# A recommendation tower on one core: pair products of tiles 2 and 3 moved in two parts, and the steps after gram 2 in another order

## The chip, the core and the metric

The kernel runs on one core of one Trainium2 chip. The metric is the device time of one execution in microseconds (us). The kernel before was timed in three runs: 116.17, 116.74 and 117.13 us, median 116.74 us.

## What is computed

A DLRM-style tower over a batch of 512 samples. Each sample has a dense vector of 128 numbers and 26 ids, one for each of 26 embedding tables. The core of the reference:

```python
e = jnp.stack([tbl_0[ids[:, 0]], ..., tbl_25[ids[:, 25]]], axis=1)      # 512 x 26 x 128
sd = jnp.einsum('bfd,bd->bf', e, dense)                                  # 26 products with the dense vector
ss = jnp.einsum('bfd,bgd->bfg', e, e)                                    # all pairs of embeddings
z = jnp.concatenate([dense, sd, ss[:, iu, ju]], axis=1)                  # pairs above the diagonal
h = jnp.concatenate([z, dense], axis=1)                                  # 607 columns
h = jnp.maximum(h @ W_top1 + b_top1, 0.0)                                # 512 columns
h = jnp.maximum(h @ W_top2 + b_top2, 0.0)                                # 256 columns
y = h @ W_top3                                                           # 1 column
```

## The kernel before

**Tiles and steps.** The batch is cut into four tiles of 128 samples (tiles 0 to 3). Each sample has 27 vectors ("slots"): the dense one, 8 from small tables, 18 from large ones. The small tables' vectors are made by one-hot matmuls for all samples (step `hot`). The large tables' vectors are gathered by GpSimd (POOL), 18 indirect DMAs of 128 rows for each tile (L383; for tile 3 L391), always one after the other. TensorE (PE) transposes gathered rows (step `turn`, L436), and ScalarE (ACT) or VectorE (DVE) copies them from PSUM into `vec` (L303). A turn handles 4 gathers or fewer. For tiles 0 to 2 it is 4, 4, 4, 4 and 2. For tile 3 the turns are 15 to 21, with 4, 4, 1, 1, 4, 2 and 2 gathers. Gathers 0 to 8 of tile 3 (turns 15 to 17) bring samples 0 to 63 of the tile, gathers 9 to 13 (turns 18, 19) bring samples 64 to 95 and half of what samples 96 to 127 need, and gathers 14 to 17 (turns 20, 21) complete samples 96 to 127.

**Pair products.** Step `gram` t, first, end computes the products of units first to end - 1 of tile t; a unit is 32 samples (L461). Two PSUM slots alternate, and ACT and DVE each copy half of a unit into `gram_sb` (L334) and add 1 to `act_pairs` and `dve_pairs`. Features lie on partitions in `gram_sb`; the first layer needs pairs on partitions. DMAs do that change: `move_pairs` (L312) copies four blocks of pairs (0, 1, 2, 3; of 128, 128, 100 and 100 rows) from `gram_sb` to `pair` (L321). For tiles 0 and 1 the SyncE queue (SP) issues all four. For tiles 2 and 3 SP issues blocks 0 and 2, and ACT issues blocks 1 and 3 (step `pairs`). Each waits until all four units of the tile are copied (L314, L315).

**Layers.** `dense` j starts the sums of the first layer with the dense part (L477), and `mlp1` j adds the four blocks of pairs in the order 0, 1, 2, 3 (L487), each after a wait for its own block. ACT and DVE apply bias and relu (L626, L722). `mlp2` j is the second layer (L512) with ACT and DVE behind it (L633, L730). `mlp3` 0 is the last layer of tiles 0 to 2 together, `mlp3` 1 that of tile 3 (L531). `warm` n is n matmuls on zeros, into a bank that nobody reads (L549). Then SP stores `y`.

**What sets the order.** The list `ORDER` (L136) holds the steps, and PE, ACT and DVE each run their share of every step in that order, each engine strictly in its own order. Waits are on semaphores. So a step that waits on one engine holds up everything behind it on that engine. POOL and SP have their own programs: POOL runs the gathers, and SP first the loads of tables and weights, then the moves of pairs of tiles 0, 1, 2 and 3, then the store.

Of the kernel before, what the change touches and what calls it, by code (L numbers as in the profile page):

```python
# [63 lines left out]
UNITS = 4  # L64
UNIT = P // UNITS
# [3 lines left out]
BLOCKS = [(0, 0, 16, 18, SIDE), (1, 0, 16, 10, 18), (2, 0, 10, 0, 10), (3, 16, SIDE, 16, SIDE)]  # L69
# [3 lines left out]
def block_rows(block):  # L73
    _, left, left_end, right, right_end = block
    return (left_end - left) * (right_end - right)
# [7 lines left out]
HALF = P // 2  # L83
JOBS = [(t * P, P) for t in range(TILES)]
LAST_JOB = len(JOBS) - 1
SP_BLOCKS = [BLOCKS] * 2 + [[BLOCKS[0], BLOCKS[2]]] * 2
ACT_BLOCKS = [[]] * 2 + [[BLOCKS[1], BLOCKS[3]]] * 2

H1, H2 = 512, 256
H1_TILES, H2_TILES = H1 // P, H2 // P  # L90
# [35 lines left out]
def turns_before(end_sample):  # L126
# [11 lines left out]
    ("hot", 3), ("pad", 29), ("turn", 2), ("hot", 4), ("pad", 30), ("turn", 3), ("hot", 5), ("pad", 31), ("turn", 4),  # L138
    ("hot", 6), ("turn", 5), ("hot", 7), ("turn", 6), ("turn", 7), ("gram", 0, 0, 4), ("turn", 8), ("turn", 9),
    ("dense", 0), ("gram", 1, 0, 4), ("mlp1", 0), ("turn", 10), ("hot", 8), ("dense", 1), ("mlp2", 0), ("turn", 11),  # L140
    ("mlp1", 1), ("hot", 9), ("turn", 12), ("turn", 13), ("mlp2", 1), ("turn", 14), ("gram", 2, 0, 4), ("pairs", 2),
    ("turn", 15), ("turn", 16), ("turn", 17), ("dense", 2), ("gram", 3, 0, 2), ("mlp1", 2), ("turn", 18), ("turn", 19),
    ("mlp2", 2), ("gram", 3, 2, 3), ("turn", 20), ("turn", 21), ("dense", 3), ("gram", 3, 3, 4), ("pairs", 3),
    ("mlp3", 0), ("warm", 10), ("mlp1", 3), ("mlp2", 3), ("mlp3", 1),
]


# [16 lines left out]
def build(nc, dense_t, ids, ids_pick, row_table, hot_tables, w1_pairs, w1_dense, w2, w3, b1, b2, ident, y):  # L164
    with ExitStack() as ctx:  # L165
        def sb(name, shape, dt):
            return ctx.enter_context(nc.sbuf_tensor(name, shape, dt))

        def psum(name, shape, dt=F32):
            return ctx.enter_context(nc.psum_tensor(name, shape, dt))  # L170

        def sem(name):
            return ctx.enter_context(nc.semaphore(name))
# [12 lines left out]
        gram_sb = sb("gram_sb", [SIDE, 2, SIDE, P], F32)  # L186
        pair = sb("pair", [P, 2, CHUNKS, P], F32)
        warm = sb("warm", [P, BATCH], BF16)
# [17 lines left out]
        turn_ps = psum("turn_ps", [P, 2, 512])  # L206
        hot_ps = psum("hot_ps", [P, 2, BATCH])
# [15 lines left out]
        pairs_in = [{block: sem(f"pairs_in{j}_{block[0]}") for block in BLOCKS} for j in range(len(JOBS))]  # L223
# [17 lines left out]
        act_pairs = sem("act_pairs")  # L241
        dve_pairs = sem("dve_pairs")
# [7 lines left out]
        dve_h2 = sem("dve_h2")  # L250
# [53 lines left out]
                        turn_ps[:, at % 2, 0:n * b].rearrange("d (n b) -> d b n", b=b))  # L304

        def pairs_moved(engine, j, chunk):
            engine.wait_ge(pairs_in[j][BLOCKS[chunk]], 16)

        def pair_rows(j, c):
            return pair[0:block_rows(BLOCKS[c]), j % 2, c, :]  # L310

        def move_pairs(engine, j, blocks):  # L312

            engine.wait_ge(act_pairs, UNITS * (j + 1))  # L314
            engine.wait_ge(dve_pairs, UNITS * (j + 1))  # L315
            if j >= 2:

                engine.wait_ge(h1_high_done, j - 1)
            for block in blocks:
                c, left, left_end, right, right_end = block  # L320
                engine.dma_start(pair_rows(j, c), gram_sb[left:left_end, j % 2, right:right_end, :]  # L321
                                 ).then_inc(pairs_in[j][block], 16)

        def gram_first(t, u, half):

# [14 lines left out]
        block = ctx.enter_context(nc.Block())  # L340

        @block.sync
        def _(sp):

            sp.dma_start(ids_sb[:, :, :], ids).then_inc(ids_in, 16)
            for i in range(N_HOT):
                if i >= TABLE_RING:

                    sp.wait_ge(hot_done, i - TABLE_RING + 1)
                    sp.wait_ge(rest1_ready, HALVES * (i - TABLE_RING + 1))  # L350
                sp.dma_start(table[:, i % TABLE_RING, :], hot_tables[i].rearrange("(p c) d -> p (c d)", c=HOT_CHUNKS)
                             ).then_inc(table_in[i], 16)
                if i == 1:
                    sp.dma_start(ident_sb[:, :], ident).then_inc(ident_in, 16)
                if i == 2:
                    sp.dma_start(dense_sb[:, :], dense_t).then_inc(dense_in, 16)
                    sp.dma_start(w1d[:, :, :], w1_dense).then_inc(w1d_in, 16)
                if i == 3:
                    sp.dma_start(w1p[:, :, :], w1_pairs).then_inc(w1p_in, 16)
                    sp.dma_start(w2_sb[:, :, :], w2.rearrange("(c p) m -> p c m", p=P)).then_inc(mlp_in, 16)  # L360
                if i == 4:
                    sp.dma_start(small[:, 0:H2_TILES], w3).then_inc(mlp_in, 16)
                    sp.dma_start(small[:, H2_TILES:H2_TILES + H1_TILES], b1).then_inc(mlp_in, 16)
                    sp.dma_start(small[:, H2_TILES + H1_TILES:], b2).then_inc(mlp_in, 16)

            for j in range(len(JOBS)):
                move_pairs(sp, j, SP_BLOCKS[j])

            sp.wait_ge(y_set, len(RESULTS))
            sp.dma_start(y, y_sb[:, :]).then_inc(y_stored, 16)  # L370
            sp.wait_ge(y_stored, 16)
# [25 lines left out]
        def _(pe):  # L397
# [173 lines left out]
        @block.scalar  # L571
        def _(act):
            act.dma_start(ids_pick_sb, ids_pick).then_inc(ids_pick_in, 16)

            def spread(i):
                act.wait_ge(ids_spread, i + 1)
                act.copy(hot_ids_f[:, i, :], spread_ids(i)).then_inc(ids_cast, 1)

            act.wait_ge(warm_set, 1)
            act.activation(y_sb[0:1, 0:1], warm[0:1, 0:1], ACT.Identity)  # L580
            act.wait_ge(ids_pick_in, 16)
            act.wait_ge(spread_cleared, 2)
            for first, end in ((0, FIRST_SPREADS), (FIRST_SPREADS, N_HOT)):
                act.copy(pick_h[0:N_HOT + 1, first:end, :], pick_sb[:, first:end, :]).then_inc(picks_set, 1)
            for i in range(6):
                spread(i)

            def pad(n):
                act.copy(vec[:, :, n], warm[:, :]).then_inc(pad_set, 1)

            def hot(k):
                i, (first, end) = HOT_STEPS[k]
                act.wait_ge(hot_done, k + 1)
                act.copy(vec[:, first:end, 1 + i], hot_part(k)).then_inc(hot_out, 1)  # L594

            def turn(at):
                if not dve_turns(at):
                    act.wait_ge(turn_done, at + 1)
                    turn_copy(act.copy, at).then_inc(act_turned, 1)

            def gram(t, first, end):
                for u in range(first, end):
                    act.wait_ge(gram_done, t * UNITS + u + 1)
                    if t >= 2 and u == 0:

                        for c in range(CHUNKS):
                            pairs_moved(act, t - 2, c)
                    for j in (0, 1):
                        last = gram_copy(act.copy, t, u, j)
                    last.then_inc(act_pairs, 1)  # L610

            def pairs(j):
                move_pairs(act, j, ACT_BLOCKS[j])

            def keep_warm(n):
                pass

            def mlp1(j):
                act.wait_ge(h1_low_done, j + 1)
                if j == 0:  # L620
                    act.wait_ge(mlp_in, 64)
                if j >= 2:

                    act.wait_ge(h2_high_done, j - 1)
                for m in (0, 1):
                    act.activation(h1_kept(j, m), h1_tile(j, m), ACT.Relu, bias=b1_sb[:, m:m + 1]).then_inc(act_h1, 1)  # L626

            def dense(j):
                pass

            def mlp2(j):
                act.wait_ge(h2_low_done, j + 1)
                act.activation(h2_kept(j, 0), h2_tile(j, 0), ACT.Relu, bias=b2_sb[:, 0:1]).then_inc(act_h2, 1)  # L633

            def mlp3(p):
                act.wait_ge(mlp3_done, p + 1)
                first, end = result_samples(p)
                act.copy(y_sb[:, first:end], y_row(p)).then_inc(y_set, 1)  # L638

            steps = {"hot": hot, "spread": spread, "turn": turn, "gram": gram, "pairs": pairs,  # L640
                     "dense": dense, "mlp1": mlp1, "mlp2": mlp2, "mlp3": mlp3,
                     "warm": keep_warm, "pad": pad}
            for name, *args in ORDER:
                steps[name](*args)
# [156 lines left out]
```

## Time and profile before

| quantity | value |
|---|---|
| median of three runs | 116.74 us (116.17 to 117.13) |
| the profiled execution, its own time | 117.09 us |
| its span, first to last instruction | 115.3 us |
| PE busy | 104.6 us, 91% of the span |
| POOL busy | 71.4 us, 62% |
| DVE busy, ACT busy | 56.0 us, 43.6 us |
| mean granted TensorE clock | 0.970 of full speed |

Times of the trace count from the span's start. The profiled execution's own time is 1.79 us longer than its span. Busy time of PE is modelled from its matmuls; a stretch in which it is busy need not be one in which it runs at full speed, and the granted clock says which of its two levels (1.2 and 2.4 GHz) it had.

### The profile page before, as it was taken

The numbers are of one execution on the slowest core, as the hardware profiler recorded it, in microseconds if no ns is written. First come the engines' busy times: TensorE is split into PE (matmuls) and PEld (weight loads), VectorE is DVE, ScalarE is ACT, GpSimd is POOL, SyncE is SP. The second block draws the span as 40 slices with busy tenths as digits, with TensorE's granted clock in tenths as the row PEclk, the third lists the DMA queues.
The fourth block names the chain that finished last, engine by engine and source line by source line (L and its number), as shares of the span: only waits on it lengthen the run. The fifth ranks groups of instructions, "written<-read, shape, count | busy, mean of one in ns | idle before, by whom it ended". The sixth has DMA issues, their size and how long they took to land.

```text
span 115.3 us, 2635 instructions
## 1 busy us (share of the span) xinstructions
PE 104.6 (91%) x1079; PEld 77.5 (67%) x1079; DVE 56.0 (49%) x153; ACT 43.6 (38%) x89; POOL 71.4 (62%) x76
## 2 busy tenths in 40 slices
PE   5699999999999999966999999999725999999993
PEld 2144454545454699956999999978615999973990
DVE  3599999995959592450632030134701133350021
ACT  5742608171726273871534212144510122241021
POOL 0787777777868777677677777777767763000000
PEclk9999999999999999999999999999995589999999
DMA  2996899472727221125326212112253211003200
GB/s 60 346 349 229 247 366 379 112 233 60 215 58 218 56 70 50 46 63 110 74 61 131 61 51 67 47 46 65 54 89 94 64 46 46 6 0 45 36 0 1
DMA packets 7199, 12.52 MB, mean 109 GB/s; under 512 B 2154, under 2 KB 4618, under 8 KB 7060
## 3 DMA queue, kind: packets, MB, share of 16 engines
q1 hardware_dynamic: 4358, 7.37, 20.5%
q0 software_dynamic: 2304, 4.72, 15.7%
q10 hardware_dynamic: 526, 0.27, 1.4%
q8 instruction: 8, 0.13, 0.5%
q14 instruction: 3, 0.02, 0.1%
HBM read 11.42 MB, written 0.00 MB: 99 GB/s over the span
## 4 chain that ended last, share of the span: by engine, by line
POOL 53%; PE 22%; issue 17%; DMA 5%; POOLq 1%; DVE 0%; ACT 0%
POOL rows L383 47%; PE h_ps L487 7%; POOL rows L391 6%; PE gram_ps L461 5%; PE hot_ps L512 3%; DMA rows<-row_table,last_ids 3%; PE h_ps L477 2%; PE turn_ps L549 2%; DMA ids_sb<-ids 2%; PE hot_ps L531 2%; PE turn_ps L436 1%; POOLq L165 1%; DVE h_sb L730 0%; ACT y_sb L638 0%; POOLq L390 0%
## 5 line engine op out<-in xcount | busy, mean ns | idle before, releaser
L383 POOL DMA_INDIRECT rows<-row_table,ids_sb x54 | 54.2, 1003 | 18.9 <-issue 16.2
L418 PE MATMUL hot_ps<-one_hot,rest 128*128 128x512 bf16 (+1 forms) x160 | 29.3, 336 | 0.0
L418 PEld LDWEIGHTS hot_ps<-one_hot,rest 128*128 128x128 bf16 x160 | 15.6, 98 | 12.1
L334 DVE COPY gram_sb<-gram_ps 26x208 f32<-26x208 f32 x32 | 11.9, 373 | 17.6 <-PE gram_ps L461 13.2
L391 POOL DMA_INDIRECT rows<-row_table,last_ids x18 | 17.0, 944 | 5.5 <-issue 5.5
L461 PE MATMUL gram_ps<-vec 128*64 128x52 f32 x512 | 18.3, 232 | 0.5 <-ACT vec L303 0.5
L461 PEld LDWEIGHTS gram_ps<-vec 128*64 128x64 f32 x512 | 17.2, 148 | 1.8 <-ACT vec L303 0.7
L594 ACT COPY vec<-hot_ps 128x512 f32<-128x512 f32 (+1 forms) x10 | 8.9, 892 | 24.7 <-PE hot_ps L418 24.7
L656 DVE TENSOR_SCALAR one_hot<-hot_ids_f 128x512 bf16<-128x512 f16 x64 | 14.8, 300 | 5.5 <-PE hot_ps L418 3.9
L436 PE MATMUL turn_ps<-ident_sb,rows 128*128 128x128 f32 x72 | 11.3, 279 | 6.0 <-DMA rows<-row_table,last_ids 4.2
L418 PE MATMUL hot_ps<-one_hot,table 128*128 128x512 bf16 (+1 forms) x80 | 15.5, 337 | 0.9 <-DMA table<-tbl 0.9
L334 ACT COPY gram_sb<-gram_ps 26x208 f32<-26x208 f32 x32 | 10.7, 333 | 14.8 <-PE gram_ps L461 12.8
L487 PE MATMUL h_ps<-pair,w1p 128*128 128x128 f32 (+1 forms) x128 | 15.3, 277 | 0.0
L487 PEld LDWEIGHTS h_ps<-pair,w1p 128*128 128x128 f32 (+1 forms) x128 | 14.6, 192 | 0.6 <-DMA pair<-gram_sb 0.4
L436 PEld LDWEIGHTS turn_ps<-ident_sb,rows 128*128 128x128 f32 x72 | 8.4, 141 | 7.8 <-DMA rows<-row_table,last_ids 4.7
L418 PEld LDWEIGHTS hot_ps<-one_hot,table 128*128 128x128 bf16 x80 | 7.7, 98 | 6.6 <-DMA table<-tbl 1.8
L303 ACT COPY vec<-turn_ps 128x512 f32<-128x512 f32 (+2 forms) x16 | 9.9, 627 | 5.0 <-PE turn_ps L436 5.0
L669 DVE TENSOR_TENSOR rest<-rest 128x512 bf16<-128x512 f32 x16 | 10.4, 688 | 0.0
L663 DVE TENSOR_TENSOR rest<-table 128x512 f32<-128x512 f32 x16 | 10.3, 680 | 0.0
L722 DVE TENSOR_SCALAR h_sb<-h_ps,small 128x128 f32<-128x128 f32 x8 | 2.4, 346 | 15.5 <-PE h_ps L487 15.5
L512 PE MATMUL hot_ps<-h_sb,w_sb 128*128 128x128 f32 x64 | 8.0, 278 | 0.1
L512 PEld LDWEIGHTS hot_ps<-h_sb,w_sb 128*128 128x128 f32 x64 | 7.4, 192 | 0.5 <-issue 0.5
(37 smaller groups left out, 47.9 us busy)
## 6 DMA issues: line engine op xcount, KB each, us to landing
table<-tbl SPq DMA_DIRECT2D x8, 512.0 KB, 4.0
w1p<-w_pairs SPq DMA_DIRECT2D x1, 1024.0 KB, 6.8
rows<-row_table,ids_sb POOLq DMA_INDIRECT x54, 3.0
w1d<-w_dense SPq DMA_DIRECT2D x1, 512.0 KB
w_sb<-w SPq DMA_DIRECT2D x1, 512.0 KB, 8.3
pair<-gram_sb SPq DMA_DIRECT2D x6, 64.0 KB, 2.6
pair<-gram_sb SPq DMA_DIRECT2D x6, 50.0 KB
rows<-row_table,last_ids POOLq DMA_INDIRECT x18, 2.6
```

The costliest lines, as they stand in the source:

```text
L303: return copy(vec[:, s:s + b, slot:slot + n], turn_ps[:, at % 2, 0:n * b].rearrange("d (n b) -> d b n", b=b))
L334: return copy(gram_sb[0:SIDE, t % 2, :, at:at + 2 * UNIT_GROUPS].rearrange("f r (g b) -> f r g b", b=2)[:, :, :, second], src)
L383: pool.indirect_dma_start(rows[:, t % ROWS_RING, n, :], None, row_table, bass.IndirectOffsetOnAxis(ids_sb[:, t, n:n + 1].bitcast(U32), 0), ...
L391: pool.indirect_dma_start(rows[:, t % ROWS_RING, n, :], None, row_table, bass.IndirectOffsetOnAxis(last_ids[:, n:n + 1].bitcast(U32), 0),) ...
L418: mm = pe.matmul(hot_part(k), high[:, c, :], one_hot[:, i % 2, c, first:end], start=(n == 0 and c == 0), stop=(n == 2 and c == HOT_CHUNKS ...
L436: mm = pe.transpose(turn_ps[:, at % 2, (n - first) * P:(n - first + 1) * P], rows[:, t % ROWS_RING, n, :], ident_sb[:, :])
L461: mm = pe.matmul(gram_ps[2 * QUAD * half:2 * QUAD * (half + 1), gram_slot(t, u), g * 2 * SIDE:(g + 1) * 2 * SIDE], vec[:, at:at + 2, :].re ...
L487: return pe.matmul(h1_tile(j, m), w1p[0:used, c, m * P:(m + 1) * P], pair_rows(j, c), start=False, stop=(c == CHUNKS - 1), skip_group_chec ...
L512: return pe.matmul(h2_tile(j, m), w2_sb[:, c, m * P:(m + 1) * P], h1_kept(j, c), start=(c == 0), stop=(c == H1_TILES - 1))
L656: dve.tensor_scalar(one_hot[:, i % 2, c, :], hot_ids_f[:, i, :], float(c), None, ALU.is_equal).then_inc(hot_ready, 1)
L663: dve.tensor_tensor(rest1[:, i % 2, part], whole, high_half(whole), ALU.subtract).then_inc(rest1_ready, 1)
L669: dve.tensor_tensor(rest2[:, i % 2, part], whole, high_half(whole), ALU.subtract).then_inc(rest2_ready, 1)
```

## The change

Three things are edited. The moves of pairs of tiles 2 and 3 are cut into two parts by samples: for tile 2 units 0 and 1 and then units 2 and 3, for tile 3 units 0 to 2 and then unit 3. The first part, of all four blocks, is issued by SP; the second part is issued by SP (blocks 0 and 2) and ACT (blocks 1 and 3) as before. A block has landed when both its parts have. The steps from turn 12 on stand in another order. And `warm` waits for the second layer of tile 2 and writes to a bank of `hot_ps`; there are 6, 2 and 4 such matmuls at three places where there were 10 at one.

```diff
-SP_BLOCKS = [BLOCKS] * 2 + [[BLOCKS[0], BLOCKS[2]]] * 2
-ACT_BLOCKS = [[]] * 2 + [[BLOCKS[1], BLOCKS[3]]] * 2
+SHARED = ([BLOCKS[0], BLOCKS[2]], [BLOCKS[1], BLOCKS[3]])
+MOVES = [
+    [(0, 4, BLOCKS, [])],
+    [(0, 4, BLOCKS, [])],
+    [(0, 2, BLOCKS, []), (2, 4, *SHARED)],
+    [(0, 3, BLOCKS, []), (3, 4, *SHARED)],
+]
...
-    ("turn", 15), ("turn", 16), ("turn", 17), ("dense", 2), ("gram", 3, 0, 2), ("mlp1", 2), ("turn", 18), ("turn", 19),
+    ("dense", 2), ("turn", 15), ("mlp1", 2), ("turn", 16), ("turn", 17), ("mlp2", 2), ("gram", 3, 0, 2), ("turn", 18),
...
-            engine.wait_ge(pairs_in[j][BLOCKS[chunk]], 16)
+            engine.wait_ge(pairs_in[j][BLOCKS[chunk]], 16 * len(MOVES[j]))
...
-        def move_pairs(engine, j, blocks):
-
-            engine.wait_ge(act_pairs, UNITS * (j + 1))
-            engine.wait_ge(dve_pairs, UNITS * (j + 1))
+        def move_pairs(engine, j, of):
+
             if j >= 2:
 
                 engine.wait_ge(h1_high_done, j - 1)
-            for block in blocks:
-                c, left, left_end, right, right_end = block
-                engine.dma_start(pair_rows(j, c), gram_sb[left:left_end, j % 2, right:right_end, :]
-                                 ).then_inc(pairs_in[j][block], 16)
+            for first, end, *of_engine in MOVES[j]:
+                for at, block in enumerate(of_engine[of]):
+                    if at == 0:
+                        engine.wait_ge(act_pairs, UNITS * j + end)
+                        engine.wait_ge(dve_pairs, UNITS * j + end)
+                    c, left, left_end, right, right_end = block
+                    engine.dma_start(pair_rows(j, c)[:, first * UNIT:end * UNIT],
+                                     gram_sb[left:left_end, j % 2, right:right_end, first * UNIT:end * UNIT]
+                                     ).then_inc(pairs_in[j][block], 16)
...
             def keep_warm(n):
-                warm_up(n, turn_ps[:, 0, :])
+                pe.wait_ge(dve_h2, LAST_JOB)
+                warm_up(n, hot_ps[:, 1, :])
```

PE's order from the first layer of tile 1 to the first layer of tile 2 before (`h_ps<-pair` is mlp1, `h_ps<-dense_sb` dense, `hot_ps<-h_sb,w_sb` mlp2, `turn_ps` a turn, `gram_ps` a gram; x counts matmuls as written, of which f32 ones take two rows of the trace for one):

```order
L487 MATMUL h_ps<-pair,w1p 128x128 x16
L418 MATMUL hot_ps<-one_hot,table 128x256 x8
L418 MATMUL hot_ps<-one_hot,rest 128x256 x16
L436 MATMUL turn_ps<-ident_sb,rows 128x128 x8
L512 MATMUL hot_ps<-h_sb,w_sb 128x128 x8
L436 MATMUL turn_ps<-ident_sb,rows 128x128 x2
L461 MATMUL gram_ps<-vec 64x52 x64
L436 MATMUL turn_ps<-ident_sb,rows 128x128 x9
L477 MATMUL h_ps<-dense_sb,w1d 128x128 x4
L461 MATMUL gram_ps<-vec 64x52 x32
L487 MATMUL h_ps<-pair,w1p 128x128 x16
```

The same stretch of PE in the changed kernel, up to the second layer of tile 2:

```order
L495 MATMUL h_ps<-pair,w1p 128x128 x16
L444 MATMUL turn_ps<-ident_sb,rows 128x128 x4
L426 MATMUL hot_ps<-one_hot,table 128x256 x8
L426 MATMUL hot_ps<-one_hot,rest 128x256 x16
L444 MATMUL turn_ps<-ident_sb,rows 128x128 x6
L469 MATMUL gram_ps<-vec 64x52 x64
L520 MATMUL hot_ps<-h_sb,w_sb 128x128 x8
L485 MATMUL h_ps<-dense_sb,w1d 128x128 x4
L444 MATMUL turn_ps<-ident_sb,rows 128x128 x4
L495 MATMUL h_ps<-pair,w1p 128x128 x16
L444 MATMUL turn_ps<-ident_sb,rows 128x128 x5
L520 MATMUL hot_ps<-h_sb,w_sb 128x128 x8
```

Turn 12 stands ahead of the last one-hot step, the second layer of tile 1 behind the products of tile 2, and the dense part and both layers of tile 2 ahead of the first products of tile 3; turns 16 and 17 stand between the two layers of tile 2.

PE's order in the last stretch before, from the first products of tile 3 (`hot_ps<-h_sb,small` is mlp3, `warm` the matmuls on zeros):

```order
L461 MATMUL gram_ps<-vec 64x52 x32
L487 MATMUL h_ps<-pair,w1p 128x128 x16
L436 MATMUL turn_ps<-ident_sb,rows 128x128 x5
L512 MATMUL hot_ps<-h_sb,w_sb 128x128 x8
L461 MATMUL gram_ps<-vec 64x52 x16
L436 MATMUL turn_ps<-ident_sb,rows 128x128 x4
L477 MATMUL h_ps<-dense_sb,w1d 128x128 x4
L461 MATMUL gram_ps<-vec 64x52 x16
L531 MATMUL hot_ps<-h_sb,small 1x384 x2
L549 MATMUL turn_ps<-warm 128x512 x10
L487 MATMUL h_ps<-pair,w1p 128x128 x16
```

And in the changed kernel:

```order
L469 MATMUL gram_ps<-vec 64x52 x32
L444 MATMUL turn_ps<-ident_sb,rows 128x128 x5
L485 MATMUL h_ps<-dense_sb,w1d 128x128 x4
L469 MATMUL gram_ps<-vec 64x52 x16
L557 MATMUL hot_ps<-warm 128x512 x6
L444 MATMUL turn_ps<-ident_sb,rows 128x128 x4
L557 MATMUL hot_ps<-warm 128x512 x2
L469 MATMUL gram_ps<-vec 64x52 x16
L539 MATMUL hot_ps<-h_sb,small 1x384 x2
L557 MATMUL hot_ps<-warm 128x512 x4
L495 MATMUL h_ps<-pair,w1p 128x128 x16
```

Between the first products of tile 3 and its last turns, both layers of tile 2 are gone and the dense part of tile 3 and six matmuls on zeros have come in; only two matmuls on zeros stand between the last turns and the last products.

SP's queue in the changed kernel, from the move of tile 2 on (before, this was two issues for tile 2 and two for tile 3, each pair behind one wait for all four units):

```order
L328 DMA pair<-gram_sb 128x1x64 [waits dve_pairs,act_pairs,h1_high_done]
L328 DMA pair<-gram_sb 128x1x64
L328 DMA pair<-gram_sb 100x1x64 x2
L328 DMA pair<-gram_sb 128x1x64 [waits dve_pairs,act_pairs]
L328 DMA pair<-gram_sb 100x1x64
L328 DMA pair<-gram_sb 128x1x96 [waits dve_pairs,act_pairs,h1_high_done]
L328 DMA pair<-gram_sb 128x1x96
L328 DMA pair<-gram_sb 100x1x96 x2
L328 DMA pair<-gram_sb 128x1x32 [waits dve_pairs,act_pairs]
L328 DMA pair<-gram_sb 100x1x32
```

Each of these two tiles now has four issues of the first part on SP ahead of the two of the second part.

## Rows read from the trace of the kernel before

**Rows 1.** The page: the span, and the granted clock in 40 slices of 2.88 us

```profile
span 115.3 us, 2635 instructions
PEclk9999999999999999999999999999995589999999
```

**Rows 2.** Timeline of PE: start us, busy us, work, [idle before it <- releaser]

```profile
75.31 2.02 PE L512 MATMUL hot_ps<-h_sb,w_sb 128*128 128x128 f32 x16
77.17 0.38 PE L436 MATMUL turn_ps<-ident_sb,rows 128*128 128x128 f32 x2
78.01 4.17 PE L461 MATMUL gram_ps<-vec 128*64 128x52 f32 x128 [0.46 <-ACT vec L303]
82.11 0.66 PE L436 MATMUL turn_ps<-ident_sb,rows 128*128 128x128 f32 x4
85.24 0.66 PE L436 MATMUL turn_ps<-ident_sb,rows 128*128 128x128 f32 x4 [2.47 <-DMA rows<-row_table,last_ids]
87.62 0.47 PE L436 MATMUL turn_ps<-ident_sb,rows 128*128 128x128 f32 x1 [1.73 <-DMA rows<-row_table,last_ids]
87.89 1.91 PE L477 MATMUL h_ps<-dense_sb,w1d 128*128 128x128 f32 x8
89.73 3.53 PE L461 MATMUL gram_ps<-vec 128*64 128x52 f32 x64
93.19 3.84 PE L487 MATMUL h_ps<-pair,w1p 128*128 128x128 f32 x32
96.87 0.71 PE L436 MATMUL turn_ps<-ident_sb,rows 128*128 128x128 f32 x5
97.42 1.95 PE L512 MATMUL hot_ps<-h_sb,w_sb 128*128 128x128 f32 x16
...
100.86 1.06 PE L477 MATMUL h_ps<-dense_sb,w1d 128*128 128x128 f32 x8
101.85 1.14 PE L461 MATMUL gram_ps<-vec 128*64 128x52 f32 x32
...
104.30 2.33 PE L549 MATMUL turn_ps<-warm 128*128 128x512 bf16 x10
106.58 3.84 PE L487 MATMUL h_ps<-pair,w1p 128*128 128x128 f32 x32
```

**Rows 3.** Chain of waits: start us, us, what (gather 8 of tile 3)

```profile
83.84 3.74 DMA rows<-row_table,last_ids
```

**Rows 4.** Timeline of POOL: last gather of tile 2, last gather of tile 3

```profile
72.60 0.94 POOL L383 DMA_INDIRECT rows<-row_table,ids_sb  x1 [0.30 <-issue]
...
95.08 0.94 POOL L391 DMA_INDIRECT rows<-row_table,last_ids  x1 [0.30 <-issue]
```

**Rows 5.** Gathered rows, 90 to 98 us: time from issue to landing

```profile
DMA to landing us min/median/max: 2.5/2.5/2.6
```

**Rows 6.** Timelines of ACT and DVE: copies of turn 14 and of products

```profile
77.58 0.37 ACT L303 COPY vec<-turn_ps 128x256 f32<-128x256 f32 x1 [0.30 <-PE turn_ps L436]
...
80.13 0.76 DVE L334 COPY gram_sb<-gram_ps 26x208 f32<-26x208 f32 x2 [0.17 <-issue]
...
82.22 0.76 DVE L334 COPY gram_sb<-gram_ps 26x208 f32<-26x208 f32 x2 [0.18 <-PE gram_ps L461]
...
103.03 0.76 DVE L334 COPY gram_sb<-gram_ps 26x208 f32<-26x208 f32 x2 [1.33 <-PE gram_ps L461]
```

**Rows 7.** Timeline of SP's queue: four moves of tile 1, issued back to back

```profile
59.04 3.06 SPq L321 DMA_DIRECT2D pair<-gram_sb  x4
```

**Rows 8.** Moves of pairs issued by SP (12 of them): time from issue to landing

```profile
DMA to landing us min/median/max: 2.5/2.6/2.7
```

**Rows 9.** Moves of pairs issued by ACT (4 of them): time from issue to landing

```profile
DMA to landing us min/median/max: 3.3/3.4/3.4
```

**Rows 10.** DMA issues: the smallest load that runs alone, KB and us to landing

```profile
ids_sb<-ids SPq DMA_DIRECT2D x1, 45.0 KB, 2.2
```

**Rows 11.** Stretch with PE idle: us, busy PE PEld DVE ACT POOL, granted clock, DMA share, GB/s

```profile
50.50:52.70 2.20, 0.48 (x4) 0.24 (x3) 0.68 (x2) 1.29 (x3) 1.59 (x3) 1.00 0.26 63
```

More of the change, by code:

```diff
@@ L140 @@
     ("dense", 0), ("gram", 1, 0, 4), ("mlp1", 0), ("turn", 10), ("hot", 8), ("dense", 1), ("mlp2", 0), ("turn", 11),
-    ("mlp1", 1), ("hot", 9), ("turn", 12), ("turn", 13), ("mlp2", 1), ("turn", 14), ("gram", 2, 0, 4), ("pairs", 2),
-    ("turn", 15), ("turn", 16), ("turn", 17), ("dense", 2), ("gram", 3, 0, 2), ("mlp1", 2), ("turn", 18), ("turn", 19),
-    ("mlp2", 2), ("gram", 3, 2, 3), ("turn", 20), ("turn", 21), ("dense", 3), ("gram", 3, 3, 4), ("pairs", 3),
-    ("mlp3", 0), ("warm", 10), ("mlp1", 3), ("mlp2", 3), ("mlp3", 1),
+    ("mlp1", 1), ("turn", 12), ("hot", 9), ("turn", 13), ("turn", 14), ("gram", 2, 0, 4), ("pairs", 2), ("mlp2", 1),
+    ("dense", 2), ("turn", 15), ("mlp1", 2), ("turn", 16), ("turn", 17), ("mlp2", 2), ("gram", 3, 0, 2), ("turn", 18),
+    ("turn", 19), ("dense", 3), ("gram", 3, 2, 3), ("warm", 6), ("turn", 20), ("turn", 21), ("warm", 2),
+    ("gram", 3, 3, 4), ("pairs", 3), ("mlp3", 0), ("warm", 4), ("mlp1", 3), ("mlp2", 3), ("mlp3", 1),
 ]
@@ L366, in _ @@
             for j in range(len(JOBS)):
-                move_pairs(sp, j, SP_BLOCKS[j])
+                move_pairs(sp, j, 0)
             sp.wait_ge(y_set, len(RESULTS))
@@ L612, in pairs @@
             def pairs(j):
-                move_pairs(act, j, ACT_BLOCKS[j])
+                move_pairs(act, j, 1)
             def keep_warm(n):
```

## Prediction

> **What bounds the kernel now.** I read the page first, for the span and the granted clock [rows 1], then the chain of waits from its end, then PE's timeline over the last 40 us [rows 2], then the timelines of POOL, ACT, DVE and SP. Up to 87.6 us the chain follows POOL's gathers: one about every 1.25 us, the last of them issued at 95.08 [rows 4] and landing 2.5 us later [rows 5], at 97.6. That time is fixed; the change touches no gather. From 87.6 us on the chain is PE alone, without a gap, and here lies the loss. The reader is to see in [rows 2] that PE first waits for gathers (2.47 us before turn 16, 1.73 us before turn 17), because turns 15 to 17 stand right behind gram 2, and only then does the work that it had ready: dense 2, gram 3 of units 0 and 1, both layers of tile 2. It reaches the last turns at about 100.4 (0.49 us ahead of the dense step at 100.86), 2.8 us after their rows landed. On top, the clock is at its lower level for two and a half slices behind these two waits [rows 1]: dense 2 takes 1.91 us where dense 3 takes 1.06, and two units of gram 3 take 3.46 us (89.73 to 93.19) where four units of gram 2 take 4.10 (78.01 to 82.11) [rows 2].
>
> **What moves, step by step.** All new times are shifts of rows.
>
> Gram 2. Turn 12 and hot 9 change places, and both end with turn 13 by 75.31 in either order. The second layer of tile 1 (mlp2 1) then leaves the place ahead of turn 14: 77.17 - 75.31 = 1.86 us [rows 2]. Turn 14 needs the gather issued at 72.60 [rows 4]; with a landing of 2.5 to 2.6 us that is there by 75.2. ACT's copy behind turn 14 ends 77.95 - 77.17 = 0.78 us after it begins [rows 2, 6], and gram 2 follows 0.06 later. So gram 2 starts at 76.15 instead of 78.01.
>
> Pairs of tile 2. DVE's copies of unit 1 ended at 80.89 and of unit 3 at 82.98 [rows 6]; 1.86 sooner they end at 79.03 and 81.12. SP begins the first part at 79.1. Four issues hold it for 3.06 us [rows 7], to 82.15, so the second part of block 0 waits 1 us behind them in SP's queue; with 2.7 us to landing [rows 8] it lands at 84.85. ACT's second part, issued at 81.2, lands at 84.6 with 3.4 us [rows 9]. Behind ACT's two issues waits its part of mlp2 1, which nobody needs before the second layer of tile 2.
>
> PE meanwhile. Gram 2 to 80.25, mlp2 1 to 82.11, dense 2 to 83.10 (0.99 us, as 100.86 to 101.85), turn 15 to 83.6, then 1.25 us of idle for pairs. Mlp1 2 runs 84.85 to 88.53 (3.68 us, as 93.19 to 96.87), turns 16 and 17 to 89.1 (five transposes in 0.55 us, 96.87 to 97.42; their gathers landed by 87.6), mlp2 2 to 90.95, gram 3 units 0 and 1 at the full clock to 93.0 (half of 4.10), turns 18 and 19 to 93.55, dense 3 to 94.55, which covers DVE's copy of turn 19, unit 2 to 95.6, and six matmuls on zeros to 97.0 (0.23 us each, 2.33 us for ten) [rows 2]. Turn 20 is done at about 97.3. So PE is ready 0.3 us before the last gather lands at 97.6; the filler costs nothing while that slack lasts, and every us beyond it costs a us.
>
> The end. Turn 21 starts at 97.6. Its copy is over 0.78 us later (the row of turn 14, also two gathers), 98.4; the two matmuls on zeros between, 0.5 us, lie beside that copy. Gram 3's last unit starts at 98.45. Before, it started at 101.85 and its copies ended at 103.79, 1.94 us later [rows 2, 6]; now they end at 100.4. SP began the first part of tile 3 when unit 2 was copied, at 95.6 - 1.07 + 1.94 = 96.5, and is free by 99.6, so the last part is not held up. Mlp1 3 began 106.58 - 103.79 = 2.79 us after the copies, when block 0 had landed. Now a quarter of the samples moves. No row shows that. The bounds are 2.8 us (size does not matter: the moves of 64 KB and 50 KB land alike, 2.5 to 2.7 [rows 8]) and 2.3 us (the 45 KB load alone, 2.2 [rows 10], plus the same 0.1). I take 2.7, near the row of the same kind with the same number of rows to move. Mlp1 3 then starts at 103.1 instead of 106.58, **3.5 us sooner**, and what follows is unchanged.
>
> **A rule against the split.** The rows say that a move lands after 2.5 to 2.7 us whatever its size. The Trainium skill (DMA: Bandwidth & Descriptors, section "Rules for kernel authors") advises to coalesce many small transfers, since under 64 KB one pays mostly overhead; by its fit (section "Anatomy of one DMA", made for the other kind of queue) of 2.0 us plus bytes over 436 GB/s, a quarter of 64 KB would land 0.1 us sooner than the whole, an estimate that would make the sum 113.6 as well. The trace agrees that size matters little. For tile 2 the split even costs: with one move, block 0 would be issued at 81.2 and land at 83.9, not 84.85. So the gain of this sum comes from the order, and hardly from the parts.
>
> **The sum.** The profiled execution took 117.09 us; less 3.5 gives **113.6 us**. It stands 0.35 us above the median of the runs, 116.74, so a median as much lower would be near 113.2.
>
> **Rivals.**
> The pairs of tile 2 land late. Eight moves and five gathers share the DMA engines from 80 to 86 us, and a gather issued beside the moves of tile 2 took 3.74 us to land where one alone takes 2.5 [rows 3, 5]. If block 0 is late by the same 1.2 us, mlp1 2 begins at 86.05; 0.3 of that is slack and 0.9 shows: 114.5. For it speaks that SP's last issues are queued behind its first; against it, that part of the data is smaller.
>
> The last gathers land late, beside the first part of tile 3, by the same 1.2 us: 114.8. Against it: that part is issued at 96.5, 1.4 us after the last gather, so its data overlaps only the gather's end.
>
> The clock falls. PE idles about 1.25 us before mlp1 2 and, with six fewer matmuls on zeros, 1.4 us before mlp1 3. The fall at 86 us came after 4.2 us of idle in 4.9 us [rows 2]; PE idle for 1.7 of 2.2 us at 50.5 left the clock at 1.00 [rows 11]. Should it fall before mlp1 2 or for part of the tail, some 3 us of work at the lower level cost 3 us: 116.6, no change. On the other side lies this: it falls in the gap before mlp1 3 and stays down to the end. The tail behind 103.1 holds 6.4 us of matmuls (3.94 to the second layer, 2.0 of that, 0.5 of the last), which would double: 120.0, slower. It decides from 3.5 us of tail work at the lower level on.
>
> The split does nothing and the order alone pays: 113.7, the same number, told apart only by a run.
>
> **How the numbers follow.** Chance 0.70 for the sum, with its own range 113.0 to 114.2 (landing 0.4 sooner, the last rows or copies a few tenths later); 0.13 for late pairs, 0.06 for late gathers, 0.05 for the clock without loss of the whole gain, 0.03 for 120, 0.03 for a better one. The range goes from 112.8 (landing 2.3, and a median below the profile) to 115.0, which takes in both late cases. A measurement of this kernel can tell about 1% from no change. Faster by over 1% (under 115.6) is 0.70 + 0.13 + 0.06 + 0.03, less a little: 0.90; within 1% 0.06; slower 0.04.
>
> **What would show it.** Gram 2 at 76.1 to 76.3; mlp1 2 starting at 84.5 to 85.2 right behind an idle of about 1.2 us that pairs end; a granted clock of 1.00 from 84 us to the end, and gram 3's two units in about 2.1 us; turn 21 at 97.6 to 97.8, released by gathered rows; mlp1 3 at about 103.1, 2.6 to 2.8 us after the last copies. Wrong would be: PE reaching turn 20 after 97.6 (then the pairs of tile 2 or the filler bind), a landing of the last part above 3 us, or dips of the clock behind 100 us.

## The result and the profile after

The changed kernel takes 113.62 us (median of four runs, 113.40 to 114.16), the kernel before in the same set 116.79 us (116.17 to 117.13). The ratio is 0.9741, with a 95% interval of 0.9688 to 0.9795. In a later set the same two kernels took 114.23 us (113.28 to 115.06) and 116.07 us (114.38 to 117.62), and the ratio there is 0.9885 (0.9817 to 0.9954). The two ratios can only be understood with one fact: the granted clock falls in most executions of the kernel before and in some it does not, and a ratio leaves out the executions far above the fastest. Of 51 later runs of the kernel before, 9 had a mean clock of 0.999 or more (median 114.52 us) and 42 a lower one (median 116.46 us); all ten runs of the changed kernel listed above had 1.00.

| quantity | before | changed |
|---|---|---|
| profiled execution, its own time | 117.09 us | 113.69 us |
| span | 115.3 us | 111.9 us |
| mean granted clock | 0.970 | 1.000 |
| gram 2 starts | 78.01 | 76.91 |
| last gather lands | 97.6 | 98.1 |
| turn 21's rows on PE | after 100.4 | 98.18 |
| last mlp1 starts | 106.58 | 103.20 |

The page of the changed kernel, the lines that answer to [rows 1]: the span, and the granted clock in 40 slices.

```profile
span 111.9 us, 2644 instructions
PEclk9999999999999999999999999999999999999999
```

The slices of 5, 5 and 8 are gone. PE's timeline of the changed kernel (start us, busy us, work, idle before it and what ended it), the lines that answer to [rows 2]:

```profile
72.40 0.60 PE L444 MATMUL turn_ps<-ident_sb,rows 128*128 128x128 f32 x4
...
76.91 4.16 PE L469 MATMUL gram_ps<-vec 128*64 128x52 f32 x128 [0.63 <-DVE vec L308]
...
85.20 3.84 PE L495 MATMUL h_ps<-pair,w1p 128*128 128x128 f32 x32 [0.82 <-DMA pair<-gram_sb]
...
91.31 2.08 PE L469 MATMUL gram_ps<-vec 128*64 128x52 f32 x64
...
97.39 0.38 PE L444 MATMUL turn_ps<-ident_sb,rows 128*128 128x128 f32 x2
...
98.18 0.44 PE L444 MATMUL turn_ps<-ident_sb,rows 128*128 128x128 f32 x2 [0.41 <-DMA rows<-row_table,last_ids]
...
99.18 1.14 PE L469 MATMUL gram_ps<-vec 128*64 128x52 f32 x32
...
103.20 3.84 PE L495 MATMUL h_ps<-pair,w1p 128*128 128x128 f32 x32 [0.53 <-DMA pair<-gram_sb]
```

PE waits where the prediction put waits: 0.82 us for the pairs of tile 2, 0.41 us for the last gather, and 0.53 us for the last move. Two units of gram 3 take about 2.0 us (91.31 to the turns at 93.31) where before they took 3.46. Two steps of the chain of waits (start us, us, what) show what bounds the end now:

```profile
95.69 2.45 DMA rows<-row_table,last_ids
...
101.20 1.96 DMA pair<-gram_sb
```

From the last gather on, everything is a tail of fixed work: turn, copy, products, copies, move, two layers.

### The profile page after: what moved, and what is told of

It reads as the page before. It is cut to its first block, busy times and chain, and to the rows that moved or that the text cites. A ratio compares the mean times of both kernels' runs of the same rounds, so it can differ in the third digit from the quotient of the medians.

```text
span 111.9 us, 2644 instructions
## 1 busy us (share of the span) xinstructions
PE 102.5 (92%) x1076; PEld 75.5 (67%) x1081; DVE 56.4 (50%) x153; ACT 43.9 (39%) x89; POOL 71.8 (64%) x76
## 4 chain that ended last, share of the span: by engine, by line
POOL 40%; PE 34%; issue 13%; DMA 9%; DVE 1%; ACT 0%; SPq 0%
POOL rows L391 33%; PE h_ps L495 10%; PE gram_ps L469 8%; POOL rows L399 8%; PE hot_ps L520 5%; PE hot_ps L426 5%; PE turn_ps L444 3%; DMA rows<-row_table,ids_sb 2%; PE h_ps L485 2%; DMA rows<-row_table,last_ids 2%; DMA ids_sb<-ids 2%; DMA pair<-gram_sb 2%; DVE vec L308 1%; PE hot_ps L557 0%; DVE gram_sb L342 0%
## 5 line engine op out<-in xcount | busy, mean ns | idle before, releaser
L665 DVE TENSOR_SCALAR one_hot<-hot_ids_f 128x512 bf16<-128x512 f16 x64 | 15.3, 306 | 4.9 <-PE hot_ps L426 3.5
L469 PE MATMUL gram_ps<-vec 128*64 128x52 f32 x512 | 16.8, 222 | 0.8 <-DVE vec L308 0.6
L469 PEld LDWEIGHTS gram_ps<-vec 128*64 128x64 f32 x512 | 15.8, 138 | 2.4 <-issue 1.0
L635 ACT ACTIVATE h_sb<-h_ps,small 128x128 f32<-128x128 f32 x8 | 2.5, 363 | 14.0 <-PE h_ps L495 14.0
```

The costliest lines, as they stand in the source:

```text
L469: mm = pe.matmul(gram_ps[2 * QUAD * half:2 * QUAD * (half + 1), gram_slot(t, u), g * 2 * SIDE:(g + 1) * 2 * SIDE], vec[:, at:at + 2, :].re ...
L665: dve.tensor_scalar(one_hot[:, i % 2, c, :], hot_ids_f[:, i, :], float(c), None, ALU.is_equal).then_inc(hot_ready, 1)
```

## Experiments

The twelve experiments (e1 to e4, e5 to e8, e9 to e12) make three sets, each beside the kernel before on one chip; the second and the third set are on the same chip. "Full clock" is a mean granted clock of 0.999 or more. Theory 1 is that the order gives the gain and the parts only shorten the last landing. Theory 2 is that most of the gain is the clock's.

### Old order, waits filled: `e4_old_order_filled` and `e12_old_filled_again`

```diff
-    ("turn", 15), ("turn", 16), ("turn", 17), ("dense", 2), ("gram", 3, 0, 2), ...
+    ("turn", 15), ("warm", 10, 2), ("turn", 16), ("warm", 7, 2), ("turn", 17), ("dense", 2), ("gram", 3, 0, 2), ...
...
-            def keep_warm(n):
-                warm_up(n, turn_ps[:, 0, :])
+            def keep_warm(n, read):
+                pe.wait_ge(dve_h2, read)
+                warm_up(n, hot_ps[:, 1, :])
```

> The kernel before with ten matmuls on zeros between turns 15 and 16 and seven between turns 16 and 17, so that PE does not idle there; order and moves as before. Theory 2 (the clock carries most of the gain): the granted clock stays at 1.00, dense 2 takes 1.06 us instead of 1.91 and two units of gram 3 2.1 instead of 3.5, PE is 2.2 us sooner at every later step: 116.8 - 2.2 = 114.6 us. Theory 1 alone (the clock's loss is made up elsewhere): 116 us or more.

> Old order, whole moves, ten and seven matmuls on zeros in the waits: the corner of the square with neither order nor parts, beside the changed kernel on one chip. 114.7 us, 1.0 us above the changed kernel; order and parts together are then worth 1.0 us, and the rest of the measured gain is the clock's.

Measured: 114.67 us (113.79 to 116.18), and in the later set 114.74 us (114.58 to 115.63), beside 116.19 and 116.07 us of the kernel before. Ten of the twelve executions are at the full clock, and their median is 114.69 us. The kernel before took 114.52 us where it kept its clock by itself, so nothing beyond the clock shows. The ratios to the kernel before are 0.9885 (0.9796 to 0.9975) and 0.9969 (0.9911 to 1.0028), the second not clear of 1; the gain in the medians is in how often the clock stays up. Nothing of the order or the moves was changed; 17 matmuls on zeros were added. PE's timeline of the first:

```profile
82.96 2.32 PE L549 MATMUL hot_ps<-warm 128*128 128x512 bf16 x10
85.47 0.66 PE L436 MATMUL turn_ps<-ident_sb,rows 128*128 128x128 f32 x4 [0.19 <-DMA rows<-row_table,last_ids]
85.97 1.67 PE L549 MATMUL hot_ps<-warm 128*128 128x512 bf16 x7
...
88.07 1.06 PE L477 MATMUL h_ps<-dense_sb,w1d 128*128 128x128 f32 x8
89.07 2.08 PE L461 MATMUL gram_ps<-vec 128*64 128x52 f32 x64
```

Dense 2 takes 1.06 us instead of 1.91, gram 3's two units 2.0 instead of 3.46. The windows of 86.5 to 93 us (length; busy time of PE, PEld, DVE, ACT, POOL; granted clock; DMA share; GB/s), first of the kernel before, then of this one:

```profile
86.50:93.00 6.50, 5.38 (x71) 5.15 (x73) 1.04 (x3) 0.74 (x3) 4.97 (x6) 0.50 0.27 70
```

```profile
86.50:93.00 6.50, 6.23 (x96) 5.21 (x94) 1.78 (x5) 1.66 (x5) 4.87 (x6) 1.00 0.29 72
```

The clock is at 0.50, its lower level, in the one and at 1.00, its upper one, in the other. What remains between the filled old order and the changed kernel, side by side in the third set, is 114.74 against 114.23 us. In that set the kernel before takes 116.07 us: filling the waits alone gives 1.3 of the 1.8 us that the changed kernel gives. So in the medians more than half of the gain is the clock's, and theory 2 holds in size. My expectation for e12 put 1.0 us between it and the changed kernel; it is 0.5 us in this set. The two variants of the changed kernel below that move tile 2 whole stand 1.1 us under the filled old order of their sets (e3 113.59 beside 114.67, e11 113.67 beside 114.74), so what order and parts give together is 0.5 to 1.1 us.

### The moves: `e1_order_only` and `e3_tile2_whole`

```diff
 # e1: both lines; e3: the line of tile 2 alone
-    [(0, 2, BLOCKS, []), (2, 4, *SHARED)],
-    [(0, 3, BLOCKS, []), (3, 4, *SHARED)],
+    [(0, 4, *SHARED)],
+    [(0, 4, *SHARED)],
```

> The changed kernel with every move of pairs whole again (both tiles in one part, as before); order and filler as changed. Theory 1 (the order pays, the parts only shorten the last landing): pairs of tile 2 start mlp1 2 some 0.8 us sooner, which the wait for the last gathers swallows; the last move lands 2.6 to 2.8 us after its issue where the changed kernel had 2.0; so 113.6 + 0.7 = 114.3 us. Rival (the parts pay at least half): 115.2 us or more.

> The changed kernel with the move of tile 2 whole again, that of tile 3 in two parts. Theory 1 (the split of tile 2 costs at its place and is hidden): mlp1 2 starts 0.5 to 1.0 us sooner after gram 2 than in the changed kernel, PE waits longer for the last gathers, the end stays: 113.6 us. Rival (PE sets the arrival at turn 20): 112.8 to 113.1 us.

Measured in one set: 114.21 us (113.66 to 114.69) with whole moves, 113.59 us (113.01 to 114.01) with tile 3 alone in parts. The parts of tile 3 are worth 0.6 us, as expected, though the two ranges overlap. The traces agree: from the last products to the last mlp1 it is 4.77 us with whole moves (98.59 to 103.36) and 4.03 us in e3 (99.15 to 103.18). The moves issued in the last 5 us (KB, us to landing), first with whole moves, then with tile 3 in parts:

```profile
pair<-gram_sb SPq DMA_DIRECT2D x1, 64.0 KB, 2.7
pair<-gram_sb ACTq DMA_DIRECT2D x1, 64.0 KB, 3.3
```

```profile
pair<-gram_sb SPq DMA_DIRECT2D x1, 16.0 KB, 2.0
pair<-gram_sb ACTq DMA_DIRECT2D x1, 16.0 KB, 2.2
```

The parts of tile 2 are worth nothing that the times show (113.59 without, 113.62 with, two sets). PE's timeline with tile 2 whole tells why:

```profile
84.12 3.98 PE L495 MATMUL h_ps<-pair,w1p 128*128 128x128 f32 x32 [0.29 <-DMA pair<-gram_sb]
...
98.15 0.44 PE L444 MATMUL turn_ps<-ident_sb,rows 128*128 128x128 f32 x2 [1.13 <-DMA rows<-row_table,last_ids]
```

Its gram 2 starts at 76.35, so mlp1 2 starts 7.8 us behind gram 2 where the changed kernel needs 8.3 (76.91 to 85.20): half a us sooner without the split. PE then waits 1.13 us instead of 0.41 for the last gather, and the end is the same.

### The parts in the old order: `e2_parts_only`, `e7_old_filled_parts`, `e10_old_parts_short_fill`

```diff
 # e2: the diff's move_pairs and MOVES, with the ORDER of before and its ten matmuls on zeros
 # e7: the same and
+    ("turn", 15), ("warm", 10, 2), ("turn", 16), ("warm", 7, 2), ("turn", 17), ...
 # e10: the same and
+    ("turn", 15), ("warm", 6, 2), ("turn", 16), ("warm", 3, 2), ("turn", 17), ...
```

> The kernel before with the moves in two parts, and nothing of the new order. Theory 1: the last part lands 2.0 us after its issue where before it was 2.7, so 116.8 - 0.6 = 116.2 us; the waits of 2.5 and 1.7 us before turns 16 and 17 and the lower clock behind them stay. Rival (the parts pay at least half): 115.2 us or less.

> The kernel before with both the filled waits before turns 16 and 17 and the moves in two parts, in the old order: with the old order filled (114.67 us, whole moves), the new order with whole moves (114.21) and the changed kernel (113.62) it makes a square at the full clock. If order and parts simply add, the parts take off 0.6 us as they do in the new order: 114.1 us, and what the new order itself gives at the full clock is 0.4 to 0.5 us. Rival (the new order is needed for the parts to pay): 114.6 us.

> Old order, moves in two parts, and six and three matmuls on zeros before turns 16 and 17 instead of ten and seven: with parts the waits there were 1.35 and 0.69 us, not 2.5 and 1.7, so the longer filler delayed the work behind it. If the parts shorten the end in the old order too: 114.0 us at the full clock. Rival (they give nothing there): the 114.7 of the old order with whole moves.

Measured: e2 115.36 us (113.69 to 116.67; ratio to the kernel before 0.9988, 0.9922 to 1.0054), e7 114.93 us (113.77 to 116.23), e10 114.64 us (113.69 to 115.42). The last compares with 114.74 us for whole moves in the same set: in the old order the parts give 0.1 us, not 0.6. PE's timeline of e10 shows where they went:

```profile
98.47 0.44 PE L444 MATMUL turn_ps<-ident_sb,rows 128*128 128x128 f32 x2 [0.85 <-DMA rows<-row_table,last_ids]
98.75 1.06 PE L485 MATMUL h_ps<-dense_sb,w1d 128*128 128x128 f32 x8
99.73 1.14 PE L469 MATMUL gram_ps<-vec 128*64 128x52 f32 x32
100.81 1.45 PE L539 MATMUL hot_ps<-h_sb,small 128*1 128x384 f32 x4
102.19 2.33 PE L557 MATMUL hot_ps<-warm 128*128 128x512 bf16 x10
104.36 3.73 PE L495 MATMUL h_ps<-pair,w1p 128*128 128x128 f32 x32
```

Mlp1 3 stands directly behind the ten matmuls on zeros, with no idle ahead of it. DVE's copies of the last unit run from 100.92 to 101.68; with a landing of 2.0 us block 0 is there at about 103.75, 0.6 us before PE is through with its filler. The ten were sized for a landing of 2.7 us. My expectations for e2, e7 and e10 all missed that. So the rival of e7, that the parts alone give nothing in the old order, is nearer to what was measured. The trace points to the filler, and not to the order, as what holds them up; the old order with parts and four matmuls where ten stood was not run, so this is read from the trace and not shown by a run.

E2 also shows that the fall of the clock goes where the idle goes:

```profile
84.81 0.66 PE L444 MATMUL turn_ps<-ident_sb,rows 128*128 128x128 f32 x4 [1.35 <-DMA rows<-row_table,last_ids]
86.15 0.33 PE L444 MATMUL turn_ps<-ident_sb,rows 128*128 128x128 f32 x1 [0.69 <-DMA rows<-row_table,last_ids]
...
98.60 0.69 PE L444 MATMUL turn_ps<-ident_sb,rows 128*128 128x128 f32 x2 [1.67 <-DMA rows<-row_table,last_ids]
99.08 1.92 PE L485 MATMUL h_ps<-dense_sb,w1d 128*128 128x128 f32 x8
```

Here the waits before turns 16 and 17 are 1.35 and 0.69 us, shorter than in [rows 2], probably since the moves no longer bunch beside gather 8 (not tried by itself); the clock stays up there, PE is early at the last gather, waits 1.67 us, and the dense step behind that wait takes 1.92 us instead of 1.06.

### The filler: `e5_no_filler` and `e6_long_filler`

```diff
 # e5: ("warm", 6), ("warm", 2) and ("warm", 4) taken out
 # e6:
-    ("turn", 19), ("dense", 3), ("gram", 3, 2, 3), ("warm", 6), ("turn", 20), ("turn", 21), ("warm", 2),
+    ("turn", 19), ("dense", 3), ("gram", 3, 2, 3), ("warm", 14), ("turn", 20), ("turn", 21), ("warm", 2),
```

> The changed kernel without any of its 12 matmuls on zeros behind gram 2. PE then idles about 2 us before turns 20 and 21 and about 2.5 us before the last mlp1. Theory 1 (the new order keeps PE busy enough by itself): granted clock 1.00 to the end and 113.6 us, since no matmul on zeros lies on the path. Theory 2 (the clock falls behind such idle, as it does in the kernel before): a granted clock below 1.00 behind 98 us in most runs, the last gram, mlp1, mlp2 partly at the lower level, 1.5 to 3 us more: 115.1 to 116.6 us.

> The changed kernel with 14 matmuls on zeros before turn 20 instead of 6. If PE stood 0.4 us ahead of the last gathers (its idle before turn 21 in the changed kernel), 8 more at 0.22 us are 1.7 us, of which 1.3 show: 114.9 us. Rival (PE has no slack, it sets the arrival): 115.3 us. Rival (the last gathers have far more room): 113.6 us.

Without filler: 114.28 us (113.65 to 116.79), and five of six runs have a mean clock of 0.97 or 0.985. The clock falls, as theory 2 says, but the price is smaller than I expected. Its clock row and PE's timeline:

```profile
PEclk9999999999999999999999999999999999958999
```

```profile
97.82 0.44 PE L444 MATMUL turn_ps<-ident_sb,rows 128*128 128x128 f32 x2 [1.85 <-DMA rows<-row_table,last_ids]
98.82 1.95 PE L469 MATMUL gram_ps<-vec 128*64 128x52 f32 x32 [0.56 <-issue]
...
103.65 3.84 PE L495 MATMUL h_ps<-pair,w1p 128*128 128x128 f32 x32 [0.97 <-DMA pair<-gram_sb]
```

Behind a wait of 1.85 us, a turn of 0.44 us and another 0.56 us of idle, the last gram takes 1.95 us instead of 1.14. The clock is back before the last mlp1 (3.84 us, as ever), and mlp3 0, also slower, lies beside the move. From turn 21 to the last mlp1 it takes 5.83 us where the changed kernel takes 5.02: 0.8 us. The medians of the two (114.28 and 114.23 us, two sets on one chip) do not show it, and one run of six stands at 116.79.

With 14 instead of 6 before turn 20: 114.27 us (113.66 to 117.54), where I expected 114.9. In its trace turn 20 stands behind the filler without a wait:

```profile
95.73 3.20 PE L557 MATMUL hot_ps<-warm 128*128 128x512 bf16 x14
98.77 0.60 PE L444 MATMUL turn_ps<-ident_sb,rows 128*128 128x128 f32 x4
...
103.94 3.84 PE L495 MATMUL h_ps<-pair,w1p 128*128 128x128 f32 x32 [0.52 <-DMA pair<-gram_sb]
```

Times from the span's start mislead here, since in this execution the last gather was issued at 94.21, 1.5 us sooner than in the first trace of the changed kernel. Counted from the start of gram 2 (76.28), the last mlp1 begins 27.66 us later. In the two traces of the changed kernel this is 26.29 us (76.91 to 103.20) and, in `e9_changed_again`, 26.67 us (76.43 to 103.10). So of 1.7 us added 1.0 to 1.4 show in the traces, near the 1.3 that I expected, and in the medians nothing that stands clear of the runs' spread. The wait before turn 21, 0.41 us in the one trace of the changed kernel, is 0.76 us in the other.

### The second layer of tile 1 put back: `e8_layer_back`

```diff
-    ("mlp1", 1), ("turn", 12), ("hot", 9), ("turn", 13), ("turn", 14), ("gram", 2, 0, 4), ("pairs", 2), ("mlp2", 1),
+    ("mlp1", 1), ("turn", 12), ("hot", 9), ("turn", 13), ("mlp2", 1), ("turn", 14), ("gram", 2, 0, 4), ("pairs", 2),
```

> The changed kernel with the second layer of tile 1 back in front of turn 14. By the sum gram 2 starts 1.86 us later, the second part of block 0 of tile 2 lands as much later, mlp1 2 begins 1.9 us later, of which the 0.4 us that PE waits before turn 21 are covered: +1.5 us, 115.1 us. Rival (gram 2 has room, its products are not on the path): 113.6 us.

Measured: 115.52 us (115.12 to 120.77), with the seven runs at the full clock at a median of 115.25. So it is some 1.0 us slower than the changed kernel on the same chip (114.23) and no better than the old order with its waits filled (114.74), both of another set. Without this one step, gram 2 ahead of a layer that nobody waits for, the rest of the new order gives nothing. Its PE timeline:

```profile
78.84 4.17 PE L469 MATMUL gram_ps<-vec 128*64 128x52 f32 x128 [0.46 <-ACT vec L308]
...
87.53 3.84 PE L495 MATMUL h_ps<-pair,w1p 128*128 128x128 f32 x32 [2.99 <-DMA pair<-gram_sb]
...
104.89 3.84 PE L495 MATMUL h_ps<-pair,w1p 128*128 128x128 f32 x32 [0.52 <-DMA pair<-gram_sb]
```

PE has nothing left to do while the pairs of tile 2 move, and idles 2.99 us before mlp1 2, which starts 2.3 us later than in the changed kernel (85.20), a little more than the 1.9 us that I expected, and PE arrives at turn 20 late. The clock did not fall for it: the windows of the wait and of what follows (columns as above) have a granted clock of 1.00, though no wait of PE shown here is longer.

```profile
84.50:87.50 3.00, 0.04 (x1) 0.00 (x0) 0.69 (x1) 0.00 (x0) 2.39 (x3) 1.00 0.51 119
87.50:91.00 3.50, 3.47 (x31) 3.48 (x32) 0.00 (x0) 0.04 (x1) 2.59 (x4) 1.00 0.19 50
```

### The changed kernel again, and a smaller last turn: `e9_changed_again`, `e11_late_turn_small`

```diff
 # e11, with tile 2 whole as in e3
-TURN_SIZES = [[4, 4, 4, 4, 2]] * (TILES - 1) + [[4, 4, 1, 1, 4, 2, 2]]
+TURN_SIZES = [[4, 4, 4, 4, 2]] * (TILES - 1) + [[4, 4, 1, 1, 4, 3, 1]]
...
-    ("turn", 19), ("dense", 3), ("gram", 3, 2, 3), ("warm", 6), ("turn", 20), ("turn", 21), ("warm", 2),
+    ("turn", 19), ("dense", 3), ("gram", 3, 2, 3), ("warm", 8), ("turn", 20), ("turn", 21), ("warm", 1),
```

> The changed kernel as it is, beside the other three on one chip. 113.6 us, granted clock 1.00 in every run. It is the corner of the square with new order and parts.

> The changed kernel with the move of tile 2 whole, the last two turns of 3 and 1 gathers instead of 2 and 2, and 8 and 1 matmuls on zeros around them instead of 6 and 2. If the last gather sets the end, what follows it gets shorter by one transpose and by a copy of 128 columns instead of 256 (0.29 us instead of 0.42): 113.3 to 113.4 us. Rival (PE sets the arrival): 113.6 us or, with the longer filler, more.

Measured in one set: 114.23 us (113.28 to 115.06) for the changed kernel, 0.6 us above what I expected and above the 113.62 us of the result, and 113.67 us (112.94 to 114.37) for the other. E11 is the fastest of its set and below the changed kernel by 0.5 us in the median, twice what I expected, but the ranges overlap (ratios to the kernel before 0.9885, 0.9817 to 0.9954, and 0.9859, 0.9798 to 0.9921), so that it beats the changed kernel is not shown. Against e3 (113.59 us in the first set), from which it differs in the last turns alone, nothing is left. Its trace shows no gain of that size either:

```profile
99.06 0.51 ACT L308 COPY vec<-turn_ps 128x384 f32<-128x384 f32 x1 [2.25 <-PE turn_ps L444]
99.17 0.29 DVE L308 COPY vec<-turn_ps 128x128 f32<-128x128 f32 x1 [2.26 <-PE turn_ps L444]
99.62 1.14 PE L469 MATMUL gram_ps<-vec 128*64 128x52 f32 x32 [0.27 <-ACT vec L308]
```

In this execution turn 20 waited for its rows, which were complete only 3.85 us after the last of its gathers was issued, where the last gathers before took 2.5 us [rows 5], and ran together with turn 21, so the last gram waits for ACT's copy of three gathers, 0.51 us, and not for DVE's small one, 0.29 us. That gather in the chain of waits:

```profile
94.57 3.85 DMA rows<-row_table,last_ids
```

## Why the prediction was right, point by point

**The sum.** 3.5 us were predicted against the profiled execution; it moved from 117.09 to 113.69 us, 3.4 us, and the last mlp1 from 106.58 to 103.20. The predicted 113.6 us is the median of the first set. That it is met so closely is luck: the last gather and the copies behind it came 0.7 us later than in the sum (the last copies ended at 101.12, not 100.4), the last landing took 0.6 us less, and the two cancelled. In the later set (e9) the median was 114.23 us.

**Gram 2.** Predicted 1.86 us sooner. In the changed kernel's execution everything up to the first layer of tile 1 was 0.78 us later (72.40 for the step behind it, 71.62 before); gram 2 starts 4.51 us behind that point, where it was predicted 4.53 behind. Right, and e8 shows its worth by taking it away.

**Pairs of tile 2 and PE's work behind them.** Predicted idle 1.25 us, measured 0.82: mlp1 2 starts 8.29 us behind gram 2, where the sum had 8.70, which fits a smaller move that lands sooner. It is not so in every execution; in e8, with the same moves, mlp1 2 starts 8.69 us behind gram 2. From mlp1 2 to turn 20 PE took 12.19 us (85.20 to 97.39); the sum had 12.15. Right.

**The last gather.** Predicted at 97.6, measured at 98.14: the whole of POOL's row of gathers ran 0.6 us later in this execution (the last issued at 95.69, at 95.08 before). That the gathers' end is fixed holds within an execution; between executions it moves, and the sum took one execution's value. In the traces kept here the last gather is issued between 94.10 (e1) and 95.82 us (e11).

**The last landing.** This is the term that was mis-sized: I took 2.7 us from the last copies to mlp1 3, near the upper bound, because moves of 64 KB and 50 KB land alike. It is 2.08 us (101.12 to 103.20), of which the move itself takes 1.96, below the lower bound of 2.3. The reading behind it was wrong. [rows 8] names 12 moves, but its 2.5 to 2.7 us are of moves of 64 KB alone; for those of 50 KB the trace of the kernel before gives no landing:

```profile
pair<-gram_sb SPq DMA_DIRECT2D x6, 64.0 KB, 2.6
pair<-gram_sb SPq DMA_DIRECT2D x6, 50.0 KB
```

Even with both known they would not have told: 128 rows of 64 KB and 100 rows of 50 KB are both rows of 512 bytes, and the split changes the bytes of a row, to 128 in the last part. The estimate worked out from the Trainium skill (DMA: Bandwidth & Descriptors, section "Anatomy of one DMA"), 0.1 us sooner, was just as far off; here the measurement decides. The advice of the Trainium skill (DMA: Bandwidth & Descriptors, section "Rules for kernel authors") to coalesce small transfers fits the move of tile 2, where the parts give nothing, and not that of tile 3, where a quarter is all that is left to wait for. The queue rows of the page (packets, MB, share of 16 engines' span), first before, then changed, fit this:

```profile
q10 hardware_dynamic: 526, 0.27, 1.4%
```

```profile
q10 hardware_dynamic: 526, 0.12, 0.7%
```

This queue holds ACT's moves and one small load. It has the same 526 packets with less than half of the bytes, and they take half of the engines' time (about 49 ns a packet before, 24 ns after, from the share times 16 engines times the span).

**Order, parts and clock.** The sum was right and its story was not whole. It said that the gain comes from the order and hardly from the parts. It did count what the lower clock cost (dense 2 and gram 3 in [rows 2]), but as part of what the order wins, and it missed that filling two waits with matmuls on zeros wins more than half of it with the order as it was (114.7 us). Against the kernel before in its own full-clock executions, 114.52 us, the changed kernel is 0.3 to 0.9 us faster. And the parts are worth 0.6 us in the new order, where I wrote that a version without them would take 113.7; it took 114.21.

**The rivals.** Late pairs did not come. Late gathers did not come in the first trace of the changed kernel, where the last one landed in 2.45 us, but the rival was real: in e11, with the same move of tile 3's first part, the rows of turn 20 were complete 3.85 us after the last issue. The clock stayed up in the changed kernel, with idle of 0.63, 0.82, 0.41 and 0.53 us where the prediction feared 1.25 and 1.4. E5 shows that this rival was real too: without the filler the clock falls before the last gram. The price was 0.8 us of trace, far from the 3 to 6 us that I gave it, because the clock came back before the long tail. The prediction also misread how much idle came before the fall in the kernel before. It counted 4.2 us of idle, both waits. The windows (columns as above) put the fall behind 86.0 us; a mean of 0.64 between the levels 1.00 and 0.50 makes it 86.14, early in the second wait, which runs from 85.9 to 87.6 us:

```profile
85.50:86.00 0.50, 0.40 (x4) 0.16 (x2) 0.00 (x0) 0.07 (x1) 0.50 (x1) 1.00 0.79 120
86.00:86.50 0.50, 0.00 (x0) 0.00 (x0) 0.00 (x0) 0.50 (x1) 0.20 (x2) 0.64 0.51 69
```

So about 2.7 us of idle came before it (2.47 us, and 0.24 us behind the 0.66 us of turn 16). That is less than e8's wait of 2.99 us, which left the clock up.

**Still open.** The parts, the order and the filler of the square (e9, e10, e12 in one set: 114.23, 114.64, 114.74 us) differ by less than the runs of each spread. Why the changed kernel's runs at full clock differ by up to 1.8 us (113.28 to 115.06) no trace here shows. The two traces of it differ in when the gathers begin to run and in little else; that the last gather is issued anywhere in 1.7 us over all traces is of the same size, and whether it is the cause stays open. What decides whether the clock falls behind a wait stays open as well.

## What to carry to other kernels

A wait of the matmul engine can cost twice: its own length, and what the lower clock takes from the work behind it. Here some waits did and some did not, so look at the granted clock behind each wait, and try a filled wait (one line) before a new order, since the pair tells how much is order and how much is clock. Work that nobody waits for belongs into such a wait, and work whose result must travel (here the products whose pairs are moved) ahead of it. Filler is sized for the wait it hides: when the wait gets shorter, the filler becomes the bound, and the gain does not show until it is cut too (here read from the trace of e10, not tried by a run).

## What the hardware showed that I had not expected

The moves of pairs, from SBUF to SBUF, land sooner with fewer bytes in the same number of rows: issued by SP in 2.7 us with 64 KB and 2.0 with 16 KB, issued by ACT in 3.3 and 2.2 to 2.3. The granted clock was at its lower level behind a wait of 1.67 us (e2) and behind one of 1.85 us with a short turn after it (e5), while the wait of 1.7 us in [rows 11] and one of 2.99 us (e8) left it up; and the same kernel before, with the same program, kept its clock in 9 of 51 executions.
